# First stage of a fused feed-forward, attention, feed-forward kernel: order of loads, 1 - mu and weight splits changed

**Trace summary.** How to read it: one execution, slowest core, us unless ns; L and a number is a source line. 1 busy time by engine, 2 the same in 40 slices (tenths; PEclk the granted TensorE clock), 3 DMA queues, 4 the chain that set the end, 5 groups by cost and what they waited for, 6 DMA issues and landing times.

```text
span 169.8 us, 3560 instructions; the slowest of 8 cores (164.7 to 169.8 us)
## 1 busy us (share of the span) xinstructions
PE 145.7 (86%) x1016; PEld 133.9 (79%) x1016; DVE 137.0 (81%) x289; ACT 97.6 (57%) x162; POOL 85.5 (50%) x62
## 2 busy tenths in 40 slices
PE   6618777939999889999999994999988998999980
PEld 6608666829998779999998974999978997889970
DVE  0459999999599963995689899777889788979974
ACT  3127649970886875631086880379751559767820
POOL 0026929942399799745053397040791206807350
PEclk9985899995999999999999999999999999999998
DMA  4799200000000000000000000000120000000225
GB/s 144 165 335 268 80 0 6 0 0 0 4 0 0 4 0 4 0 4 0 2 0 4 2 0 0 4 0 0 55 73 1 2 4 0 0 0 4 86 99 185
DMA packets 5825, 6.52 MB, mean 38 GB/s; under 512 B 560, under 2 KB 4912, under 8 KB 5808
## 3 DMA queue, kind: packets, MB, share of 16 engines
q1 hardware_dynamic: 5248, 5.90, 11.1%
q10 hardware_dynamic: 560, 0.40, 0.9%
HBM read 4.20 MB, written 2.10 MB: 37 GB/s over the span
## 4 chain that ended last, share of the span: by engine, by line
PE 56%; DVE 18%; issue 11%; DMA 6%; ACT 3%; POOL 1%; SPq 1%; DVEq 0%; ACTq 0%; POOLq 0%
PE ps_d L382 6%; DMA w_fv<-in_f_wv 6%; PE ps_b L312 6%; PE ps_d L326 6%; PE ps_a L312 5%; PE ps_b L320 5%; PE ps_c L312 5%; PE ps_c L320 4%; PE ps_a L320 4%; DVE spread L752 4%; PE ps_b L446 3%; DVE z_f L676 3%; DVE z_a L676 2%; PE ps_b L289 2%; DVE gate L710 2%
## 5 line engine op out<-in xcount | busy, mean ns | idle before, releaser
L256 POOL TENSOR_TENSOR res<-res,gate 128x512 f32<-128x512 f32 x9 | 13.2, 1471 | 18.3 <-DVE gate L710 18.3
L834 POOL TENSOR_TENSOR rstd<-var,minus_half 128x4 f32<-128x4 f32 x8 | 8.5, 1067 | 26.6 <-DVE var L672 26.6
L676 DVE TENSOR_SCALAR z_f<-res,neg_mean,rstd 128x256 f32<-128x256 f32 x22 | 17.9, 861 | 0.8 <-POOL rstd L834 0.7
L663 DVE BATCH_NORM_STATS2 stats<-res 128x6 f32<-128x256 f32 x32 | 11.8, 414 | 5.7 <-DMA res<-in_x 5.0
L843 POOL TENSOR_TENSOR res<-res,bo_all 128x1024 f32<-128x1024 f32 x4 | 9.9, 2484 | 7.2 <-DVE z_a L676 4.6
L231 POOL TENSOR_TENSOR mix0k_l<-mix0k,mix0k_h 128x1024 fp32r<-128x1024 f32 x4 | 9.6, 2410 | 7.1 <-ACT mix0k_h L543 7.1
L382 PE MATMUL ps_d<-z_a 128*128 128x256 f32 (+1 forms) x64 | 11.2, 328 | 0.1
L289 PE MATMUL ps_a<-constants,z_f 128*128 128x128 f32 x32 | 6.5, 317 | 5.5 <-ACT z_f L507 4.1
L238 POOL TENSOR_TENSOR act_l<-act_k,act_h 128x1024 fp32r<-128x1024 f32 x4 | 11.2, 2792 | 0.0
L382 PEld LDWEIGHTS ps_d<-z_a 128*128 128x128 f32 x64 | 10.0, 191 | 1.1 <-issue 0.3
L570 ACT ACTIVATE gate<-ps_a 128x1024 f32<-128x1024 f32 x5 | 5.1, 1027 | 9.8 <-PE ps_a L320 9.8
(11 more groups left out here) (205 smaller groups left out, 531.0 us busy)
## 6 DMA issues: line engine op xcount, KB each, us to landing
res<-in_x SPq DMA_DIRECT2D x7, 256.0 KB, 8.6
out<-res SPq DMA_DIRECT2D x7, 256.0 KB, 2.2
res<-in_x ACTq DMA_DIRECT2D x1, 256.0 KB, 3.6
w_fk<-in_f_wk SPq DMA_DIRECT2D x1, 256.0 KB, 5.9
w_fr<-in_f_wr SPq DMA_DIRECT2D x1, 256.0 KB, 9.6
w_fv<-in_f_wv SPq DMA_DIRECT2D x1, 256.0 KB, 9.8
w_k<-in_wk SPq DMA_DIRECT2D x1, 256.0 KB, 8.0
wq_d<-in_wq SPq DMA_DIRECT2D x1, 256.0 KB, 8.4
```

Of the source, the lines that this page charges most:

```text
L256: eng.tensor_tensor(stream, stream, gate[q % 2][:, part, :], ALU.add).then_inc(added[ADD_BY[2 * q + h]].sem, 1)
L663: dve.bn_stats(stats_of[n, b][:, t, :], res[b][:, t, :]).then_inc(stat[n].sem, 1)
L676: dve.tensor_scalar(z[:, t, :], res[b][:, t, :], neg_mean[n, b][:, t:t + 1], rstd[n, b][:, t:t + 1], ALU.add, ALU.mult).then_inc(made.sem, 1)
L834: pool.tensor_tensor(rstd[n, b][:, :], var[n, b][:, :], minus_half[:, :], ALU.pow).then_inc(rstd_made[n].sem, 1)
```

**Timings so far.**

| | before |
|---|---|
| median of 3 runs | 170.02 us (169.81 to 181.49) |
| profiled execution, slowest core | span 169.8 us (cores 164.7 to 169.8) |
| TensorE matmul busy | 145.7 us (86%) |
| VectorE busy | 137.0 us (81%) |
| ScalarE busy | 97.6 us (57%) |
| GpSimd busy | 85.5 us (50%) |
| mean granted TensorE clock, slowest core | 0.966 |

**Task.**

```python
def ffn(x):                      # mu_r, mu_k: one value per channel
    x_prev = x shifted by one token (zeros in front)
    xr = mu_r * x + (1.0 - mu_r) * x_prev
    xk = mu_k * x + (1.0 - mu_k) * x_prev
    return sigmoid(xr @ W_r.T) * (square(relu(xk @ W_k.T)) @ W_v.T)

# x: (32, 512, 256) f32
x = x + 0.5 * ffn(layernorm(x))
x = x + attention(layernorm(x))  # Wq, Wk, Wv, Wo, bo; 16 heads of 16, softmax over head pairs
x = x + 0.5 * ffn(layernorm(x))
```

**Modification.** ScalarE's queue issues mu ahead of the second half of batch 0, and only the identity's 128 columns of the masks after it; the other columns are loaded last but one on SyncE's queue, with a semaphore of their own. VectorE makes the moments of batch 0 ahead of 1 - mu, and those of batch 1 after the k mixes of batch 0. The splits of `fv`, `fr` and `k` move back on ScalarE and GpSimd, `fk` and `fr` on VectorE. The first `warm` goes from 18 to 22 products.

```diff
--- before.py
+++ after.py
@@ -151,6 +151,7 @@
 
 
         constants_in, mu_in_done = signal("constants_in", 16), signal("mu_in_done", 16)
+        masks_in = signal("masks_in", 16)
         weight_in = {w: signal(f"weight_in_{w}", 16) for w in ("fk", "fr", "fv", "k", "o", "q", "v")}
         bo_in_done = signal("bo_in_done", 16)
         x_in = [signal(f"x_in{b}", 16) for b in range(2 * B)]
@@ -271,6 +272,7 @@
             load_weight("k", wk, raw["k"])
             load_x(sp, 3, 0); load_x(sp, 3, 1)
             load_weight("q", wq, wq_d); load_weight("v", wv, wv_d); load_weight("o", wo, raw["o"])
+            sp.dma_start(constants[:, P:2 * P + H], masks[:, P:2 * P + H]).then_inc(masks_in.sem, 16)
             sp.dma_start(bo_all[:, :], bo_in).then_inc(bo_in_done.sem, 16)
 
             for b in range(B):
@@ -416,6 +418,7 @@
 
             def sum_scores(b):
                 pe.wait_ge(*score_part_made.at(b))
+                pe.wait_ge(*masks_in.at(0))
                 pe.matmul(d_high[0:H, 0, 0:H], head_of, score_part[:, :], start=True, stop=True).then_inc(score_done.sem, 1)
 
             def spread_attention(b):
@@ -469,7 +472,7 @@
                     pe.matmul(ps_d[:, 0:P], blank[:, :], blank[:, :], start=True, stop=True)
 
             pe.wait_ge(blank_set.sem, 1)
-            warm(18)
+            warm(22)
             pe.wait_ge(constants_in.sem, 16)
             turn_f(0, 0); turn_f(0, 1); warm(8); k_high(0, 0); k_high(0, 1); turn_f(1, 0); turn_f(1, 1); k_low(0)
             r_high(0, 0); r_high(0, 1); r_low(0); v_high(0, 0); v_high(0, 1); v_low(0, 0); v_low(0, 1); k_high(1, 0)
@@ -609,15 +612,14 @@
                     act.wait_ge(*heads_done.at(b - 1))
                 act.activation(mixed_v_h[:, :, :], d_low, ACT.Copy).then_inc(mixed_v_h_made.sem, 1)
 
+            act.dma_start(mu[:, :, :], mu_in).then_inc(mu_in_done.sem, 16)
             load_x(act, 0, 1)
-            for dst, src, done in ((mu[:, :, :], mu_in, mu_in_done), (constants[:, :], masks, constants_in)):
-                act.dma_start(dst, src).then_inc(done.sem, 16)
+            act.dma_start(constants[:, 0:P], masks[:, 0:P]).then_inc(constants_in.sem, 16)
 
             act.wait_ge(halves_set.sem, 1)
             act.activation(row_sum[:, :], minus_half[0:H, 0:1], ACT.Tanh)
-            act.wait_ge(mu_in_done.sem, 16)
-            split_high("fk"); normalize_f(0, 0); split_high("fv"); split_high("fr"); scale(0, "k", 0); scale(0, "k", 1)
-            split_high("k"); mix_high(0, "k", 0); mix_high(0, "k", 1); scale(0, "r", 0); scale(0, "r", 1); split_high("o")
+            split_high("fk"); normalize_f(0, 0); act.wait_ge(mu_in_done.sem, 16); scale(0, "k", 0); scale(0, "k", 1)
+            split_high("fr"); mix_high(0, "k", 0); mix_high(0, "k", 1); split_high("fv"); scale(0, "r", 0); split_high("k"); scale(0, "r", 1); split_high("o")
             mix_high(0, "r", 0); scale(1, "k", 0); mix_high(0, "r", 1); scale(1, "k", 1); relu(0); scale(1, "r", 0)
             square_high(0); square(0); mix_high(1, "k", 0); scale(1, "r", 1); mix_high(1, "k", 1); make_gate(0)
             mix_high(1, "r", 0); mix_high(1, "r", 1); normalize_f(2, 0); relu(1); square_high(1); square(1); make_gate(1)
@@ -735,6 +737,7 @@
             def mask_scores(b):
 
                 dve.wait_ge(*g_done.at(b))
+                dve.wait_ge(*masks_in.at(0))
                 dve.scalar_tensor_tensor(out=masked[:, :, :], in0=ps_d[:, 0:P].rearrange("p (d b) -> p d b", b=H),
                                          scalar=SCORE, in1=same_d, op0=ALU.mult, op1=ALU.mult).then_inc(masked_made.sem, 1)
                 dve.wait_ge(*masked_made.at(b))
@@ -790,9 +793,9 @@
                 dve.tensor_tensor(res[b][:, half, :], tok(ps)[:, half, :], res[b][:, half, :], ALU.add).then_inc(x2_made.sem, 1)
 
             dve.memset(minus_half[:, :], -0.5).then_inc(halves_set.sem, 1)
-            stats("1", 0, 0); stats("1", 0, 1); one_less_mu(); moments("1", 0); stats("1", 1, 0); split_low("fk")
-            stats("1", 1, 1); normalize_f(0, 1); moments("1", 1); stats("1", 2, 0); split_low("fr"); mix_prev(0, "k", 0)
-            mix_prev(0, "k", 1); normalize_f(1, 0); normalize_f(1, 1); mix_prev(0, "r", 0); mix_prev(0, "r", 1)
+            stats("1", 0, 0); stats("1", 0, 1); moments("1", 0); one_less_mu(); stats("1", 1, 0); normalize_f(0, 1)
+            split_low("fk"); mix_prev(0, "k", 0); mix_prev(0, "k", 1); stats("1", 1, 1); moments("1", 1); split_low("fr")
+            stats("1", 2, 0); normalize_f(1, 0); normalize_f(1, 1); mix_prev(0, "r", 0); mix_prev(0, "r", 1)
             stats("1", 2, 1); stats("1", 3, 0); mix_prev(1, "k", 0); stats("1", 3, 1); moments("1", 2)
             mix_prev(1, "r", 0); moments("1", 3); mix_prev(1, "k", 1); act_low(dve, 0); mix_prev(1, "r", 1)
             normalize_f(2, 1); apply_gate(0, 0); apply_gate(0, 1); add_ffn(dve, 0, 0); normalize_f(3, 0)
@@ -845,7 +848,7 @@
 
             pool.memset(blank[:, :], 0.0).then_inc(blank_set.sem, 1)
             pool.wait_ge(halves_set.sem, 1)
-            root("1", 0); split_low("fv"); root("1", 1); split_low("k"); mix_low(pool, 0, "k"); split_low("o")
+            root("1", 0); root("1", 1); mix_low(pool, 0, "k"); split_low("fv"); split_low("k"); split_low("o")
             mix_low(pool, 0, "r"); root("1", 2); root("1", 3); mix_low(pool, 1, "k"); mix_low(pool, 1, "r"); root("a", 0)
             add_bias(0); add_ffn(pool, 1, 0); add_ffn(pool, 1, 1); mix_low(pool, 2, "k"); root("a", 1)
             mix_low(pool, 2, "r"); add_bias(1); mix_low(pool, 3, "k"); act_low(pool, 2); mix_low(pool, 3, "r")
```

**Effect.** Change in run time: +1.8%.

| | before | after |
|---|---|---|
| median | 170.29 us | 173.76 us |
| ratio to before, 95% interval | | 1.0185 [1.0122, 1.0249] |
| profiled execution, slowest core | span 169.8 us | 172.96 us, span 171.4 us |
| TensorE matmul busy | 145.7 us | 147.2 us |
| VectorE busy | 137.0 us | 136.7 us |

The kernel became slower: 1.0185 of the time before, about 3.1 us (170.29 x 0.0185); whether by more than 2% the interval leaves open. The forecast was 168.6 us. The engines do the same work but for eight passes of warm products; what moved is when it starts.

A forecast was written before the change was run, and what follows sets the result against it. The prediction took the first stage to be bound by a relay of VectorE, ScalarE, GpSimd and TensorE. The low part of r starting about 1.4 us earlier gave 170.0 - 1.4 = 168.6 us, range 166.6 to 170.6.

The forecast's parts named there:

- The gain by leaving out the wait for mu: VectorE, first stage: without its 2.06 us wait for mu, the second half of batch 0 is normalised 1.85 us earlier, near 10.9.
- The k mixes earlier: First stage, batch 0: with splits and other statistics out of the way, the first k mix comes out some 2.5 us earlier.
- The root of batch 1 "near 16, not 15.46": GpSimd: k mixes end near 14.4; 0.75 us of statistics and 0.7 of moments then put this root near 16, not 15.46.
- Two normalisations slip in ahead of GpSimd's pass, the four end at 21.2: VectorE, batch 1: if two normalisations run between root and GpSimd's low part, they end near 21.2 us instead of 22.6.
- All of it lasts to the end: After the low part of r, starting about 1.4 us earlier, work is unchanged and nearly all the gain lasts: 168.6 us.
- The way to the other side: Late root and normalisations wait out 6.3 us of GpSimd passes, r 1 us later, TensorE clock lower: about 171.5 us; slower 0.04.

**Why the prediction was wrong.**

The change made the kernel 1.85% slower (interval 1.22% to 2.49%). The main cause is one move in VectorE's list: the moments of batch 1 stand behind the two k mixes of batch 0 (a mix adds (1 - mu) times the token before; k and r are the two inputs of the feed-forward net). That delays the root of batch 1 on GpSimd (15.46 to 18.08 us on the slowest core, 14.87 to 17.05 in the median of the cores), then the four normalisations of batch 1 (end 21.31 to 23.77), and through them the r mix, its low part and the first `fv` product (27.48 to 30.37). Shown both ways: in the kernel before, the late moments alone cost 1.1% (173.15 us, ratio 1.0110, interval 1.0045 to 1.0174); in the changed kernel, moments put early brought it from 1.0185 to 1.0066 (172.33 us).

**The gain by leaving out the wait for mu: missed.** The prediction took the 2.06 us in which VectorE waited for mu out of the time to the first root. Two things were wrong. That wait was not on the chain that ended last: on all eight cores of the trace before, the chain ran through the load of a weight for ScalarE's splits, on the slowest core `fv`, which landed at 13.37 us, ahead of the scales of the k mix. This is read from the traces; no run left out the wait for mu alone. And the prediction kept the landing of the second half of batch 0 from that trace, though the change issues it behind mu. That half landed after 7.0 us, where it took 3.6 on the slowest core before, and VectorE waited 3.57 us for it; the first moments came at 8.73 instead of 8.57 in the median of the cores. In the trace before, that half was already late on other cores (up to 6.6 us), and the kernel's time is its slowest core's. With the half put first again the changed kernel took 172.72 us, ratio 1.0121, an interval (1.0043 to 1.0199) that overlaps the whole change's. The new transfers alone, in the kernel before, cost only 0.4%: the late data is the smaller part.

**The k mixes earlier: right in direction, too large.** Forecast 2.5 us; 1.1 us on the slowest core (15.97 to 14.86), 1.5 in the median of the cores. VectorE's half of batch 0 was normalised at 11.51 on the slowest core, not at 10.9, since the root came late. ScalarE's half, out of the way at 10.54 before, came later still, at 11.84, so TensorE made all its eight turns in one row from 12.59 to 14.81; before, two were made ahead and the last six ended at 14.91. The granted clock of the turns was 0.5 of full speed in both.

**The root of batch 1 "near 16, not 15.46": the step that failed.** The root stands behind the k mixes by its place in the list, and the prediction did say so; but it put the end of the k mixes at 14.4 us and they ended at 16.45. Of these 2.05 us, 1.4 is their later start, 0.2 their longer run (1.59 us instead of 1.39), and 0.45 was an error of the sum: a start 2.5 us earlier, at 13.47, and 1.39 us of work end at 14.86, not 14.4. The statistics and moments behind them took 1.6 us, close to the 1.45 forecast. The root started at 18.08. So the term for the delay was 0.5 us and measured 2.6. All that makes the k mixes late now makes batch 1 late too, which it did not before.

**Two normalisations slip in ahead of GpSimd's pass, the four end at 21.2: missed.** One slipped in on the slowest core, at 19.51, before the pass at 19.69, as only a step of 0.20 us lay between root and pass. The others took turns with the low part of the k mix and two weight splits, ended at 24.81, and had TensorE waiting. The end was 3.6 us behind the forecast: 2.1 by the root and 1.5 by this.

**All of it lasts to the end: right in kind.** The `fv` product came 2.9 us late in the median of the cores, the kernel 3.1 us late, and from that product to the end passed 139.8 us, 140.5 before. It was a loss that lasted, not a gain.

**The way to the other side: right mechanism, too small.** Late root, normalisations behind GpSimd's passes, TensorE idle and at the lower clock was named and priced at 171.5 us; 173.76 was measured. It put the start of the passes at 17.3 us, with the root of before; they started at 19.69, behind the late root, and the low part of r was 2.2 us late on the slowest core (25.25 to 27.44), not 1. From 24 to 28 us TensorE ran at 0.50 of full speed where it had 1.00. A range that ended at 170.6 left this way out, though it was named.

**The splits.** Moved back by themselves they measured 0.7% (ratio 1.0072, interval 1.0033 to 1.0112). In the median of the cores the low part of r started at 24.67 instead of 23.94, behind three weight splits on GpSimd; but the slowest core of that trace had its `fv` product at 27.46, no later than before, so the cause of the 0.7% is open.

**What is left.** Alone, the late moments, the loads and the splits cost 1.1, 0.4 and 0.7%; that is 2.2%, more than the 1.85 of all together, so the parts overlap or the noise hides their size. With early moments and the splits back the changed kernel still took 171.56 us, ratio 1.0074, where early moments alone had left 1.0066. The four more warm products and the rest of VectorE's new order were not tried by themselves; what makes these 0.7% stays open.

**What to carry to other kernels.**

An item moved behind another in an engine's list inherits all that the other waits for: find who waits for the moved item, and put the estimate on that wait, with its own error, before counting what the other gains. Moments that feed three more engines belong in the idle time ahead of a wait, not behind it: here that move alone was worth 1.2%. Before pricing an idle stretch, look whether the chain that ended last passes through it; here it passed through a weight's load on all eight cores, and not through the wait for mu. And a wait that ends when something small lands is no free time if what the next step needs lands at nearly the same moment, on any core: read the landing on all cores, since the slowest sets the time.

**What the runs showed of the hardware.**

VectorE's normalisation (128x256 f32, SBUF to SBUF) and GpSimd's passes kept each other waiting for whole instructions. Alone two took 0.73 us. Beside back-to-back GpSimd passes of 2.4 or 1.3 us one normalisation ended with each pass: four took 6.04 us where all met a pass, 5.30 where one slipped in ahead of the first, and 3.49 where three did. The durations of the four in the changed kernel, from the answer on that tile (minimum, median, maximum in ns):

```profile
L678 DVE TENSOR_SCALAR z_f<-res,neg_mean,rstd x4: 412/1348/2437, 19.5 to 23.5; 128x256 f32<-128x256 f32 x4
```

VectorE's mixes, which read PSUM and one SBUF tensor, kept their 0.7 us each beside such passes (0.72 us at 27.37, beside the low part of r). By the Trainium skill, SBUF — State Buffer, section SBUF: two separate sides, VectorE and GpSimd share a port pair that is "an **exclusive lock**, not a bandwidth split", held for the whole instruction by whichever started first, when the VectorE instruction runs in a two-port mode or has two SBUF inputs. The durations agree with a lock, 0.41 us against up to 2.44; in which mode the normalisation runs no run here shows.

A small transfer ahead of a large one on the same queue was not free. In four traces with the 2 KB of mu issued first, the 256 KB behind it landed 4.7 to 7.4 us after issue (5.3 to 7.0 in the changed kernel). In four with the 256 KB first it landed after 3.5 to 4.1 us on 16 of the 32 cores and after 5.5 to 7.4 on the others. So the late landings were as late either way; what was missing with mu ahead were the early ones. What decides between early and late no run here shows.
